# Layer 3 head attention with its softmax on ScalarE head by head, and a different layer 1 prelude

### What does this kernel compute?

```python
# layer 1, theta: angle of the rotation, from a running sum of dt
dt = softplus(proj[..., -4:] + dt_bias)
inv_freq = 1.0 / 10000.0 ** (arange(32) / 32)
theta = cumsum(dt, axis=1)[..., None] * inv_freq       # (2, 1024, 4, 32)
Bm, Cm = rope(Bm, theta), rope(Cm, theta)              # uses cos(theta), sin(theta)

# layer 3: attention between the 16 heads of one token
q, k, v = ((x @ W.T) split into 16 heads of 8)
att = softmax(einsum('nqhd,nkhd->nhqk', q, k) / sqrt(8), axis=3)
out = einsum('nhqk,nkhd->nqhd', att, v) @ Wo.T + bo
```

### Which lines change?

In the head attention the maximum is negated and scaled into a bias, the subtraction goes, and ScalarE takes the exponential in 16 instructions of 16 columns, each with its head's bias and with the row sum read from ScalarE's accumulator. The sums and reciprocals are double buffered, the exponential of round q waits for the scaling of round q-2, and the scaling stands behind the product in VectorE's program. In the prelude the carried sums come from one scan instruction, the angles are in turns (the frequencies come divided by 2 pi), so one rounding and one subtraction reduce them, they are worked in two halves, and the cosine is a sine of a quarter turn less the magnitude.

```diff
--- before.py
+++ after.py
@@ -526,13 +526,16 @@
             sb1 = lambda n, s, d=F32: ctx1.enter_context(nc.sbuf_tensor(n, s, d))
             sem1 = lambda n: cleared(nc, n, used)
             RAW, AB, EX, LN = (sb1(n, [P, TH]) for n in ("s_RAW", "s_AB", "s_EX", "s_LN"))
-            NEGA, CAR, TOTA, ET = sb1("s_NEGA", [P, H1]), sb1("s_CAR", [P, TH]), sb1("s_TOTA", [P, TH]), sb1("s_ET", [P, TH])
-            TOT, CUM = sb1("s_TOT", [P, TH]), sb1("s_CUM", [P, TH])
+            NEGA, TOTA, ET = sb1("s_NEGA", [P, H1]), sb1("s_TOTA", [P, TH]), sb1("s_ET", [P, TH])
+            CAR, TOT, CUM, KEEP = sb1("s_CAR", [P, B, H1, TPB]), sb1("s_TOT", [P, B, H1, TPB]), sb1("s_CUM", [P, TH]), sb1("s_KEEP", [P, B, H1, TPB])
             ANG, TURN = sb1("s_ANG", [P, TH, 32]), sb1("s_TURN", [P, TH, 32])
-            dt_made, ab_ready, soft_ready, a_ready, dt_ready, sums_made = (sem1(n) for n in (
-                "dt_made", "ab_ready", "soft_ready", "a_ready", "dt_ready", "sums_made"))
-            decay_ready, decays, ang_ready, sin_ready, ex_ready, wi_high, ns_high, split_low = (sem1(n) for n in (
-                "decay_ready", "decays", "ang_ready", "sin_ready", "ex_ready", "wi_high", "ns_high", "split_low"))
+            MAG, QTR = sb1("s_MAG", [P, TH, 32]), sb1("s_QTR", [P, 1])
+            HALF = TH // B
+            by_head = lambda a: a.rearrange("p (b c h) -> p b h c", b=B, h=H1)
+            dt_made, ab_ready, soft_ready, a_ready, dt_ready, sums_made, keep_ready = (sem1(n) for n in (
+                "dt_made", "ab_ready", "soft_ready", "a_ready", "dt_ready", "sums_made", "keep_ready"))
+            decay_ready, decays, ang_ready, mag_ready, ex_ready, wi_high, ns_high, split_low = (sem1(n) for n in (
+                "decay_ready", "decays", "ang_ready", "mag_ready", "ex_ready", "wi_high", "ns_high", "split_low"))
             with nc.Block() as block:
                 @block.tensor
                 def _(pe):
@@ -562,14 +565,21 @@
                     nc.scalar.activation(EC[:, :], PS[3][:, 0:TH], ACT.Exp).then_inc(decays, 1)
                     nc.scalar.activation(ET[:, :], TOTA[:, :], ACT.Exp).then_inc(decays, 1)
                     nc.scalar.activation(WED[:, :], AB[:, :], ACT.Exp).then_inc(decays, 1)
-                    act.wait_ge(ang_ready, 1)
-                    nc.scalar.activation(SIN[:, :, :], ANG[:, :, :].rearrange("p (t h) f -> p t (h f)", h=H1), ACT.Sin)\
-                        .then_inc(sin_ready, 1)
-                    nc.scalar.activation(COS[:, :, :], ANG[:, :, :].rearrange("p (t h) f -> p t (h f)", h=H1), ACT.Sin,
-                                         scale=0.5).then_inc(sin_ready, 1)
+                    flat = lambda a, b: a[:, HALF * b:HALF * b + HALF, :].rearrange("p t f -> p (t f)")
+                    tiles = lambda a, b: a[:, TPB * b:TPB * b + TPB, :].rearrange("p t f -> p (t f)")
+                    full_turn = float(np.nextafter(np.float32(2 * np.pi), np.float32(0)))
+                    for b in range(B):
+                        act.wait_ge(ang_ready, b + 1)
+                        nc.scalar.activation(tiles(SIN, b), flat(ANG, b), ACT.Sin, scale=full_turn)
+                        nc.scalar.activation(flat(MAG, b), flat(ANG, b), ACT.Abs).then_inc(mag_ready, 1)
+                        act.wait_ge(mag_ready, b + 1)
+                        nc.scalar.activation(tiles(COS, b), flat(MAG, b), ACT.Sin, bias=QTR[:, 0:1], scale=-full_turn)
 
                 @block.gpsimd
                 def _(pool):
+                    nc.gpsimd.memset(KEEP[:, :, :, 1:TPB], 1.0)
+                    nc.gpsimd.memset(KEEP[:, :, :, 0:1], 0.0)
+                    nc.gpsimd.memset(QTR[:, :], float(np.float32(np.pi / 2))).then_inc(keep_ready, 1)
                     pool.wait_ge(wi_high, 1)
                     nc.gpsimd.tensor_tensor(WI[:, 1, :], w("win", 0, 1024), WI[:, 0, :].bitcast(F32), ALU.subtract)\
                         .then_inc(split_low, 1)
@@ -595,27 +605,27 @@
                     v.wait_ge(a_ready, 1)
                     dve.link(v, ts(NEGA[:, :], NEGA[:, :], -1.0, None, ALU.mult))
                     tt(th(DTA), th(DT), rep(NEGA[:, :], NT_TILES), ALU.mult).then_inc(dt_ready, 1)
+                    v.wait_ge(keep_ready, 1)
                     v.wait_ge(sums_made, 1)
+
+                    dve.link(v, nc.vector.tensor_copy(TOT[:, :, :, :], by_head(PS[2][:, 0:TH])))
+                    scan = nc.vector.tensor_tensor_scan(CAR[:, :, :, :].rearrange("p b h c -> p (b h c)"),
+                                                        KEEP[:, :, :, :].rearrange("p b h c -> p (b h c)"),
+                                                        TOT[:, :, :, :].rearrange("p b h c -> p (b h c)"),
+                                                        0.0, ALU.mult, ALU.add)
+                    dve.link(v, scan)
+                    dve.link(v, tt(by_head(CUM[:, :]), CAR[:, :, :, :], by_head(PS[1][:, 0:TH]), ALU.add))
+                    dve.link(v, tt(CUM[:, :], CUM[:, :], PS[2][:, 0:TH], ALU.subtract))
                     dve.link(v, nc.vector.tensor_copy(TOTA[:, :], PS[4][:, 0:TH]))
-                    dve.link(v, tt(AB[:, :], TOTA[:, :], PS[3][:, 0:TH], ALU.subtract))
-                    nc.vector.tensor_copy(TOT[:, :], PS[2][:, 0:TH]).then_inc(decay_ready, 1)
-                    v.wait_ge(decay_ready, 1)
-
-                    bc = lambda a, k: a[:, :].rearrange("p (b c h) -> p b c h", b=B, h=H1)[:, :, k, :]
-                    dve.link(v, nc.vector.memset(bc(CAR, 0), 0.0))
-                    for k in range(1, TPB):
-                        dve.link(v, tt(bc(CAR, k), bc(CAR, k - 1), bc(TOT, k - 1), ALU.add))
-                    dve.link(v, tt(CUM[:, :], CAR[:, :], PS[1][:, 0:TH], ALU.add))
+                    tt(AB[:, :], TOTA[:, :], PS[3][:, 0:TH], ALU.subtract).then_inc(decay_ready, 1)
 
                     ts_magic = 12582912.0
-                    dve.link(v, tt(ANG[:, :, :], CUM[:, :].unsqueeze(2).to_broadcast([P, TH, 32]),
-                                   rep(w("freq"), TH), ALU.mult))
-                    dve.link(v, ts(TURN[:, :, :], ANG[:, :, :], 1.0 / (2 * np.pi), ts_magic, ALU.mult, ALU.add))
-                    dve.link(v, ts(TURN[:, :, :], TURN[:, :, :], ts_magic, None, ALU.subtract))
-                    for part in turn_parts():
-                        dve.link(v, stt(ANG[:, :, :], TURN[:, :, :], -part, ANG[:, :, :], ALU.mult, ALU.add))
-                    lim = float(np.nextafter(np.float32(np.pi), np.float32(0)))
-                    ts(ANG[:, :, :], ANG[:, :, :], lim, -lim, ALU.min, ALU.max).then_inc(ang_ready, 1)
+                    for b in range(B):
+                        hs = slice(HALF * b, HALF * b + HALF)
+                        dve.link(v, tt(ANG[:, hs, :], CUM[:, hs].unsqueeze(2).to_broadcast([P, HALF, 32]),
+                                       rep(w("freq"), HALF), ALU.mult))
+                        dve.link(v, ts(TURN[:, hs, :], ANG[:, hs, :], ts_magic, ts_magic, ALU.add, ALU.subtract))
+                        tt(ANG[:, hs, :], ANG[:, hs, :], TURN[:, hs, :], ALU.subtract).then_inc(ang_ready, 1)
 
                     dve.link(v, ts(CD[:, :], PS[5][:, 0:TH], 0.5, None, ALU.mult))
                     dve.link(v, stt(WS[:, :], DT[:, :], 0.5, CD[:, :], ALU.mult, ALU.add))
@@ -625,10 +635,6 @@
                         last = nc.vector.tensor_copy(ETP[64 * r:64 * r + 64, :, :],
                                                      th(ET)[64 * r:64 * r + 64, :, r::2])
                     dve.link(v, last)
-                    v.wait_ge(sin_ready, 2)
-
-                    dve.link(v, tt(COS[:, :, :], COS[:, :, :], COS[:, :, :], ALU.mult))
-                    dve.link(v, ts(COS[:, :, :], COS[:, :, :], -2.0, 1.0, ALU.mult, ALU.add))
 
         with ExitStack() as ctx1:
             sb1 = lambda n, s, d=F32: ctx1.enter_context(nc.sbuf_tensor(n, s, d))
@@ -887,14 +893,6 @@
         project_tail(c, "s1", products, None, c.NT[1], scale=RR)
 
 
-def turn_parts():
-
-    a = 6.28125
-    b = float(np.float32(np.round((2 * np.pi - a) * 2 ** 20) / 2 ** 20))
-    return a, b, 2 * np.pi - a - b
-
-
-
 def softmax_top2(c, v, LG, T, probs_exp):
@@ -1437,7 +1435,7 @@
         SCR = [PS[6 + i][:, 0:NH * NH].rearrange("p (h k) -> p h k", h=NH) for i in range(2)]
         EB = [PS[2 + i][:, 0:NH * NH].rearrange("p (h k) -> p h k", h=NH) for i in range(2)]
         SUMS = [PS[4 + i][:, 0:D].rearrange("p (h d) -> p h d", h=NH) for i in range(2)]
-        MX, SM = sb("MX", [P, NH]), sb("SM", [P, NH])
+        MX, NB, SM, RS = sb("MX", [P, NH]), two("NB", [P, NH]), two("SM", [P, NH]), two("RS", [P, NH])
         (made, copied, prod_ready, prod_read, scr_ready, e_ready, pv_ready, summed, done, turned, ot_copied) = (
             sem(n_) for n_ in ("made", "copied", "prod_ready", "prod_read", "scr_ready", "e_ready", "pv_ready",
                                "summed", "done", "turned", "ot_copied"))
@@ -1487,8 +1485,12 @@
```

(30 more changed lines are left out.)

### Where does the old version spend its time?

The page is one execution under the profiler, slowest core; times in us unless marked ns, Lnnn a source line. Parts: engine busy times, 40 slices in busy tenths (PEclk is TensorE's granted clock), DMA queues, the critical chain, the costliest instruction groups (busy, mean ns, idle before and its releaser), DMA issues. The chain is left out here.

```text
span 1330.2 us, 13838 instructions
## 1 busy us (share of the span) xinstructions
PE 905.9 (68%) x4198; PEld 690.5 (52%) x4198; DVE 858.1 (65%) x1840; ACT 632.5 (48%) x1249; POOL 697.2 (52%) x578
## 2 busy tenths in 40 slices
PE   3903438886459999992350583776525999999994
PEld 1303326765437766772120362666423777777773
DVE  2785368886648876988599435897555455544444
ACT  3744523332537767773410552110423666666664
POOL 1043325554429978993310226663222677777784
PEclk9955559999659998997585595998655999999997
DMA  4000000000010000000000000000010100000001
GB/s 155 1 0 1 0 0 1 1 1 1 23 41 1 1 1 1 1 1 1 0 0 0 1 1 0 1 1 0 0 48 0 49 24 13 16 22 25 1 1 32
DMA packets 8984, 15.45 MB, mean 12 GB/s; under 512 B 456, under 2 KB 6608, under 8 KB 8784
## 3 DMA queue, kind: packets, MB, share of 16 engines
q1 hardware_dynamic: 8624, 10.50, 2.5%
q10 hardware_dynamic: 288, 4.09, 0.7%
HBM read 13.53 MB, written 1.05 MB: 11 GB/s over the span
## 5 line engine op out<-in xcount | busy, mean ns | idle before, releaser
L207 POOL TENSOR_TENSOR RSTD<-VPE,MHALF 128x4 f32<-128x4 f32 x72 | 82.7, 1148 | 294.5 <-DVE VPE L161 294.5
L1777 POOL TENSOR_TENSOR x_GS<-x_GF,x_GS 128x512 fp32r<-128x512 f32 x128 | 173.4, 1361 | 86.0 <-ACT x_GS L1755 83.1
L1208 POOL TENSOR_TENSOR m_HS<-m_HF,m_HS 128x512 fp32r<-128x512 f32 x128 | 188.9, 1504 | 23.8 <-DVE m_HF L1219 23.0
L1714 PE MATMUL PS<-x_NS,x_WU 128*128 128x512 f32 x768 | 190.2, 403 | 0.0
L1714 PEld LDWEIGHTS PS<-x_NS,x_WU 128*128 128x128 f32 x768 | 146.2, 191 | 31.7 <-DVE x_GF L1793 2.3
L1793 DVE SCALAR_TENSOR_TENSOR x_GF<-PS,W,x_GE 128x512 f32<-128x512 f32 x128 | 95.5, 750 | 103.9 <-ACT x_GE L1747 103.9
L243 PE MATMUL PS<-W,XN 128*128 128x128 f32 x128 | 34.0, 420 | 182.9 <-ACT XN L228 92.8
L243 PEld LDWEIGHTS PS<-W,XN 128*128 128x128 f32 x128 | 22.4, 212 | 192.7 <-ACT XN L228 182.0
L1166 PE MATMUL PS<-m_NS,m_WU 128*128 128x512 f32 x384 | 115.3, 438 | 0.0
L1178 PE MATMUL PS<-m_HS,m_WD 128*128 128x512 f32 x384 | 99.7, 395 | 2.7 <-issue 2.7
L1464 PE MATMUL PS<-h_PV,W 128*128 128x128 f32 x512 | 69.8, 301 | 41.7 <-DVE h_PV L1533 41.7
(11 more groups left out here) (357 smaller groups left out, 1927.2 us busy)
## 6 DMA issues: line engine op xcount, KB each, us to landing
x_W<-in_l3w SPq DMA_DIRECT2D x8, 512.0 KB, 3.7
W<-in_pack ACTq DMA_DIRECT2D x1, 3415.5 KB
m_W<-in_l1w SPq DMA_DIRECT2D x2, 1024.0 KB, 7.8
x_W<-in_l3w SPq DMA_DIRECT2D x8, 256.0 KB, 4.1
X<-in_x SPq DMA_DIRECT2D x4, 256.0 KB, 13.8
out<-X SPq DMA_DIRECT2D x4, 256.0 KB, 2.3
W<-in_pack ACTq DMA_DIRECT2D x1, 576.0 KB, 4.7
W2S<-in_b2s SPq DMA_DIRECT2D x1, 8.0 KB
```

The costliest lines, as they stand in the source:

```text
L207: c.nc.gpsimd.tensor_tensor(c.RSTD[:, sl, :], c.VPE[:, sl, :], c.MHALF[:, 0:GT], ALU.pow).then_inc(c.rstd_ready, 1)
L1208: nc.gpsimd.tensor_tensor(HS[i % 3][:, 1, k, :], HF[i % 3][:, k, :], HS[i % 3][:, 0, k, :].bitcast(F32), ALU.subtract).then_inc(low_ready, 1)
L1714: last = nc.tensor.matmul(PS[XB[q % 3] + half][:, :], WU[e % 2][:, a, F3 * half + P * k:F3 * half + P * k + P], NS[:, b, GW * g:GW * g + G ...
L1777: nc.gpsimd.tensor_tensor(GS[i % 2][:, 1, k, :], GF[p % 4][:, :], GS[i % 2][:, 0, k, :].bitcast(F32), ALU.subtract).then_inc(gl_ready, 1)
```

### How fast was the old version?

| | |
|---|---|
| Median of three runs | 1332.68 us (1332.55 to 1338.3) |
| Profiled execution, time and span | 1331.95 us, 1330.2 us |
| Busy PE / DVE / ACT / POOL | 905.9 / 858.1 / 632.5 / 697.2 us |
| Prelude, DVE passes of 128 x 2048 | 2.29 us (two tensors), 1.23 us (a scalar) |
| Prelude, ACT sine passes of 128 x 2048 | 1.91 and 1.89 us |
| ACT table load | 1.28 us each |
| Head attention, DVE reduction to scores (L1519) | 2.30 us |
| Head attention, DVE maximum, subtraction, sum of exponentials | 0.42, 0.43, 0.42 us |
| Head attention, DVE reciprocal, scaling (L1526) | 0.25, 0.29 us |
| Head attention, ACT copy of q, k, v; exponential of 256 columns | 0.49, 0.37 us |
| Head attention, DVE idle before L1526 | 12.5 us, for TensorE |
| Granted TensorE clock, 795 to 825 us; 852 to 907 us | 0.65; 0.94 |

### What happened to the run time?

Change in run time: +1.7%.

The changed kernel takes 1358.56 us, the median of four runs (1353.83 to 1362.17), against 1334.6 us for the kernel before beside it. The ratio is 1.0174, with a 95% interval of 1.0133 to 1.0216: the change costs 23 us. The profiled execution took 1357.67 us, and its span is 1355.8 us.

What follows compares the result with a forecast made beforehand. VectorE's chain was taken to bound the prelude, and a serial loop across ScalarE, VectorE and GpSimd the head attention. 13 us less and 6.6 us more net to 5 or 6 us below 1332.7, hedged to 1328 us, range 1318 to 1352.

Steps and rivals of the forecast that it cites:

- reduction, maximum and bias 3.0 us: Head attention: VectorE's steps between GpSimd's 4.5 us and product and scaling, within 15.2 us for two rounds.
- The loop itself: Head attention: exponential block 4.4 us, product 2.2 us, reciprocal and scaling 0.6 us without overlap, 7.3 us a round.
- a longer loop: Head attention: q, k, v copy behind the previous exponentials, GpSimd, then VectorE and ScalarE steps; 15.2 us for two rounds.
- the first round: Head attention: put at 4.9 us, with fourteen rounds of 7.6 us after it, 111.3 us in all.
- The cost of the exponential pair: Head attention, ScalarE: 16-column exponential 0.18 us to its read, next start 0.09 us later; 0.27 us, 4.4 us for 16.
- The way to slower that the forecast named: Head attention: nothing starts before a read ends; pair 0.40 us, round 9.3 us, end near 1354 us; slower overall 0.28.
- The way to the first sine: Layer 1 prelude: small steps 1.6 us, then the first half of the angles 3.0 us.
- the six half passes on ScalarE: Layer 1 prelude: sine, magnitude and cosine, twice, 6.0 us, ending near 172.1 us.
- The forecast's two terms: Layer 1 prelude 13 us earlier and head attention 6.6 us more, said to net to 5 or 6 us less.

### Why was the prediction wrong?

**The main cause of the outcome.** The change was forecast to take 1328 us and took 1358.56 us, 23 us more than before by the ratio. The layer 1 prelude became 12.6 us shorter, near the 13 us forecast; the layer 3 head attention became 34.4 us longer between its first and last product with v, where 6.6 us were forecast. The step that failed is the price of the bias. The new step on VectorE that makes the bias from the row maximum, a `tensor_scalar` of 16 columns from SBUF to SBUF, was taken as a short step inside "reduction, maximum and bias 3.0 us", which leaves it some 0.3 us. It takes 0.17 us when GpSimd is idle, but in every other round of the steady state it starts 0.13 to 0.15 us behind GpSimd's 4.5 us product of q and k and ends with it: 4.34 us at 858.39, with the product ending at 862.70 and the step at 862.73. It lies in the round's chain (the product with v starts at 862.76), so the held time moves the end. With the maximum in PSUM, and no wait or order changed, the step takes 0.17 us in all 16 rounds and the kernel 1333.42 us beside 1337.14 us for the kernel before, 26 us less than the changed kernel by the ratios, give or take 6 us. Between the first and the last product with v the same run is 26.5 us shorter, which is the sum of the held times there. With GpSimd's product cut in two, the step's longest time falls from 4.36 to 2.09 us and the kernel takes 1349.86 us.

The Trainium skill, page "SBUF — State Buffer", section "Who interferes with whom", says that VectorE and GpSimd share a pair of SBUF ports, that a `tensor_scalar` can enter a mode which takes that pair, and that whichever instruction comes first has it for its whole length. The trace agrees: the step that came 0.15 us behind the product ended 0.03 us behind it. The page "VectorE: DVE Perf Modes", section "Why PSUM operands drop a tier", says that with an operand in PSUM the two-port mode isn't possible; the run with the maximum in PSUM agrees, 0.17 us beside a running product.

**The loop itself was foreseen, and its size came near, in part by luck.** The forecast had exponentials, product, reciprocal and scaling in series, and a longer loop over the copy of q, k and v and GpSimd's product, with 15.2 us for two rounds. The changed kernel takes 7.18 us from the product with v at 862.76 to the one at 869.94 and 12.07 us from there to the one at 882.01, 19.25 us together; 4.18 us of it is the time that the negation at 877.62 takes above 0.17 us. With the maximum in PSUM two rounds take 15.09 us (853.24 to 868.33), and first to last product is 112.6 us, where 111.3 us were forecast. Errors cancel in both: the block of exponentials was put 0.4 us too long and the other steps of the loop 0.3 us too short, and the first round took 7.75 us where 4.9 us were forecast, while the other fourteen took 7.49 us where 7.6 us were. So without the hold the new head attention costs 112.6 - 104.9 = 7.7 us more than the old one, where 6.6 us were forecast. That remainder comes from the serial wait: with three buffers of sums as well, so that exponentials and products overlap, the kernel takes 1309.28 us and first to last product 90.8 us, less than with the old head attention. Those three buffers alone, with the negation still held, give only 1350.44 us. Each wait takes over time from the other when that one goes, so their costs don't add: between first and last product 26.5 us go with the hold alone and 9.2 us with the serial wait alone, but 48.3 us with both.

**The cost of the exponential pair.** A pair of a 16-column exponential and its accumulator read was put at 0.27 us and a block at 4.4 us. They took 0.25 us and 4.0 us. The way to slower that the forecast named, a pair of 0.40 us and an end near 1354 us, came near the time but isn't what happened: the pair was shorter than forecast, not longer. That way lay outside the forecast's own range, which ended at 1352 us.

**The prelude.** It was forecast 13 us shorter and is 12.6 us shorter (23.9 to 11.3 us). The way to the first sine took 5.0 us where 4.6 us were put down, and the six half passes on ScalarE 6.3 us where 6.0 us were. Of the seven full passes before the sine all go or are halved, where the forecast counted six. With the new prelude and the old head attention the kernel takes 1324.99 us, ratio 0.9915, or 11 us less than before. The forecast's two terms, 13 us less and 6.6 us more, net to 6.4 us less, where it says 5 or 6.

**TensorE.** That TensorE's sums of the 16 slices have more slack was right: VectorE's wait for them before the scaling fell from 15.3 us in six waits to 5.1 us in one, although TensorE's mean granted clock was lower in this stage (0.75 from 790 to 962 us, against 0.86 from 803 to 937 us before).

**The sum, closed.** Prelude -12.6 us. Head attention from first reduction to last scaling +37.2 us: +34.4 between the products, +1.2 ahead of the first (8.8 us from the first reduction, 7.6 before), where the first negation was held 1.64 us, and +1.6 behind the last (7.9 against 6.3 us). That makes +24.6 us against +25.6 us of span; the remaining 1.0 us lies in the other stages. Of the head attention's 37.2 us, 26.5 us between the products is the hold. The missing term, not the cost of the pair, was the fault: the only way to slower that the forecast priced was ScalarE's cost, and nothing in its sum or its range stood for VectorE and GpSimd getting in each other's way.

### What carries over to other kernels?

When a change puts a new VectorE instruction with its input and output in SBUF into a chain (here a `tensor_scalar`), look at what GpSimd runs at that moment: a step of 16 columns can cost as much as GpSimd's whole instruction. If it does, move its input to PSUM, or cut GpSimd's work into shorter instructions. And when two waits lie in one loop, test them alone and together, since removing one can hand its time to the other: here 9.2 us for the second alone, and 21.8 us once the first was gone.

### What did the runs show of the hardware?

- A `tensor_scalar` of 128x16 from SBUF to SBUF took 0.17 us alone and up to 4.36 us beside a GpSimd `tensor_tensor` of 4.46 us; from PSUM it took 0.17 us in all rounds. In the changed kernel a RECIPROCAL from SBUF to SBUF at 872.15 us took 0.24 us in the middle of a GpSimd product (870.31 to 874.81), so not every SBUF-to-SBUF instruction is held.
- The hold follows the instruction: two GpSimd halves of 2.33 us held the step 2.09 us at most, and it ran between them.
- A 16-column exponential with a bias and its accumulator read start 0.25 us after the pair before, though their shown durations are 0.25 and 0.19 us at the start of a block and rise to 0.33 and 0.29 us at its end (869.40 and 869.56 us). Here the distance between starts tells what such a pair costs (16 pairs in 4.0 us), and the shown durations don't.
